# The last chunk's value projection moved ahead of its last rests, and the next-key scores ahead of the last low parts, in a fused attention and mixture-of-experts kernel

**Trace summary.** One profiled execution on the slowest core, in us unless ns is written; L12 is line 12 of the kernel. 1 busy time (PEld: TensorE's weight loads), 2 busy tenths in 40 slices (PEclk: granted clock), 3 DMA queues, 4 the chain that ended last, 5 costly groups with the idle time before them and its releaser, 6 DMA issues.

```text
span 585.9 us, 14110 instructions
## 1 busy us (share of the span) xinstructions
PE 512.5 (87%) x4378; PEld 387.8 (66%) x4379; DVE 389.1 (66%) x1017; ACT 347.9 (59%) x721; POOL 170.3 (29%) x231
## 2 busy tenths in 40 slices
PE   2998746996999997577999999999996799799996
PEld 1422125464999974266888878778875455799994
DVE  4599966463444437994999999999995482244434
ACT  6311038422555527885999999999995723355531
POOL 0277730055233330463021221111211027033330
PEclk9999977899999998995999999999999799799999
DMA  8990000002211118475744224224000001311105
GB/s 293 358 163 0 1 1 1 1 32 58 41 43 40 33 40 144 153 242 174 270 128 133 64 76 134 75 59 134 1 3 1 0 19 51 48 44 39 43 10 144
DMA packets 79501, 48.26 MB, mean 82 GB/s; under 512 B 11284, under 2 KB 75722, under 8 KB 79460
## 3 DMA queue, kind: packets, MB, share of 16 engines
q1 hardware_dynamic: 76968, 43.58, 27.2%
q0 software_dynamic: 2496, 4.22, 2.3%
HBM read 32.11 MB, written 16.58 MB: 83 GB/s over the span
## 4 chain that ended last, share of the span: by engine, by line
PE 63%; DVE 17%; issue 9%; ACT 8%; DMA 2%; POOL 1%; DVEq 0%; SPq 0%; ACTq 0%; POOLq 0%
PE PS L789 9%; PE PS L620 7%; PE PS L627 7%; PE PS L636 7%; PE PS L806 5%; PE PS L546 4%; PE PS L553 3%; DVE PS L935 3%; ACT xn L1321 3%; PE PS L746 3%; DVE arena L944 3%; PE PS L558 2%; PE PS L765 2%; PE PS L751 2%; PE PS L821 2%
## 5 line engine op out<-in xcount | busy, mean ns | idle before, releaser
L1450 ACT ACTIVATE xT<-PS,nmax 128x256 f32<-128x256 f32 x256 | 101.2, 486 | 12.1 <-DVE nmax L1225 10.9
L1221 DVE TENSOR_REDUCE mxs<-PS 128x4 f32<-128x1024 f32 x64 | 78.4, 1224 | 2.2
L1525 POOL DMA_INDIRECT token_out<-arena,slot_ids x46 | 45.2, 983 | 103.3 <-DVE arena L1100 103.3
L1384 ACT ACTIVATE arena<-PS 128x512 f32<-128x512 f32 x46 | 27.5, 597 | 75.7 <-PE PS L620 75.7
L1107 DVE TENSOR_TENSOR arena<-arena,PS 128x512 f32<-128x512 f32 x46 | 31.7, 688 | 59.3 <-PE PS L627 53.2
L1457 ACT COPY arena<-PS 128x512 f32<-128x512 f32 x128 | 70.6, 624 | 0.4 <-PE PS L789 0.4
L789 PE MATMUL PS<-C,xT 128*128 128x128 f32 x512 | 69.5, 279 | 1.1 <-ACT arena L1457 0.9
L789 PEld LDWEIGHTS PS<-C,xT 128*128 128x128 f32 x512 | 55.6, 142 | 5.9 <-ACT xT L1450 1.0
L1519 POOL DMA_INDIRECT slot_rows<-xn,slotu x32 | 31.1, 973 | 82.6 <-DVE slotu L1055 73.5
L1218 DVE COPY_PREDICATED PS<-msk,PS 128x512 f32<-128x512 uint8 x64 | 44.2, 690 | 12.7 <-POOL nsd_now L1562 6.8
L1510 POOL TENSOR_TENSOR arena<-arena 128x512 f32<-128x512 f32 x32 | 40.4, 1267 | 38.1 <-DVE arena L944 34.4
(11 more groups left out here) (152 smaller groups left out, 970.4 us busy)
## 6 DMA issues: line engine op xcount, KB each, us to landing
arena<-query_parts SPq DMA_DIRECT2D x96, 128.0 KB
query_parts<-arena SPq DMA_DIRECT2D x12, 384.0 KB, 3.2
w<-w_dram SPq DMA_DIRECT2D x2, 2048.0 KB, 14.0
arena<-key_parts SPq DMA_DIRECT2D x24, 128.0 KB
slot_rows<-crow SPq DMA_DIRECT2D x2, 1483.5 KB, 12.9
arena<-slot_rows SPq DMA_DIRECT2D x46, 64.5 KB, 1.9
w3t<-w_dram SPq DMA_DIRECT2D x8, 256.0 KB, 6.0
arena<-token_out SPq DMA_DIRECT2D x8, 256.0 KB, 4.1
```

The source lines that it names most:

```text
L1221: nc.vector.tensor_reduce(mxs[:, k % 2], main, AX_X, ALU.max).then_inc(s_max.sem, 1)
L1450: nc.scalar.activation(pr[:, k % 2, a], main[:, a], ACT.Exp, scale=SCALE, bias=nmax[:, (k // HG) % 2, h:h + 1]).then_inc(s_exp.sem, 1)
L1525: pool.indirect_dma_start(token_out[:, :], bass.IndirectOffsetOnAxis(ap=slot_ids[:, s:s + 1], axis=0), er[:, s], None, bounds_check=TOK - ...
```

**Timings so far.**

- median of 3 runs: 590.0 us (588.5 to 590.16)
- profiled execution, its own time: 588.02 us
- its span: 585.9 us
- mean granted TensorE clock: 0.95
- busy, share of the span: PE 87%, VectorE 66%, ScalarE 59%, GpSimd 29%
- chain that ended last, by engine: PE 63%, VectorE 17%, issue 9%, ScalarE 8%
- preparation of the second attention: about 234 to 267.6 us of the span

**Computes.**

```python
# x: (8, 256, 128) float32
x = x + attn_a(layernorm(x))     # gated linear recurrence
x = x + ffn(layernorm(x))        # shared expert + 1 of 8 experts per token
x = x + attn_b(layernorm(x))     # the part of this change
x = x + ffn(layernorm(x))

def attn_b(x):                   # 16 heads of 8, S = 256
    Q, K, V = heads(x @ Wq), heads(x @ Wk), heads(x @ Wv)
    term1 = einsum('bhqd,bhkd->bhqk', Q, K)
    term2 = einsum('bhqd,kd->bhqk', Q, r)          # r: sinusoid positions
    term3 = einsum('hd,bhkd->bhk', u, K)[:, :, None, :]
    term4 = einsum('hd,kd->hk', v, r)[None, :, None, :]
    scores = (term1 + term3 + _rel_shift(term2 + term4)) / sqrt(dk)
    return einsum('bhqk,bhkd->bqhd', softmax(scores), V) @ Wo + bo
```

**Change tried.** The last chunk's values go to the banks of chunk 2 (4 and 5 instead of 0 and 1). Their matmuls wait for chunk 2's values to be evicted, not for the last chunk's rests, and stand between the dots of chunks 1 and 2. TensorE now waits for the last rest just before the scores. ScalarE evicts the last values ahead of the last two middle parts. GpSimd copies the next-key scores of two tiles ahead of the last chunk's low parts LOW and UP, for which it waits for `nsd`. ScalarE waits for the last low part before attention unit 2, the first that writes over the rests.

```diff
@@ -303,6 +303,10 @@
             first = 4 * ((c + 1) % 2)
             return range(first, first + 4)
 
+        def value_banks(c):
+
+            return chunk_banks(min(c, NC - 2))[0:2]
+
         block = ctx.enter_context(nc.Block())
 
 
@@ -694,9 +698,12 @@
 
                 def values(c):
 
-                    pe.wait_ge(b_rest.sem, b_rest.item(4 * c + 3))
+                    if c == NC - 1:
+                        pe.wait_ge(b_tokv.sem, b_tokv.item(2 * c - 1))
+                    else:
+                        pe.wait_ge(b_rest.sem, b_rest.item(4 * c + 3))
                     for n in range(4 * c, 4 * c + 4):
-                        for ahead, bank in zip(range(2), chunk_banks(c)):
+                        for ahead, bank in zip(range(2), value_banks(c)):
                             ins = nc.tensor.matmul(PS[:, bank, n % 4 * D:(n % 4 + 1) * D],
                                                    xT[:, n * P + ahead:(n + 1) * P + ahead], W[:, W_BV:W_BV + D],
                                                    start=True, stop=True)
@@ -718,10 +725,12 @@
                     values(c - 2)
                     project_chunk(c)
                 values(NC - 2)
-                for c in range(NC - 1):
-                    dots(c)
-                dots(NC - 1)
+                dots(0)
+                dots(1)
                 values(NC - 1)
+                dots(2)
+                dots(3)
+                pe.wait_ge(b_rest.sem, b_rest.item(4 * NC - 1))
                 pe.wait_ge(b_tokv.sem, b_tokv.item(2 * NC - 1))
                 pe.wait_ge(b_nsd.sem, b_nsd.item(0))
 
@@ -1413,6 +1422,12 @@
                     act.wait_ge(b_rest.sem, b_rest.item(4 * c + t))
                     nc.scalar.copy(part(c, t, 1), rests[:, c % 2, t]).then_inc(b_mid.sem, 1)
 
+                def evict_values(c):
+                    act.wait_ge(b_tok.sem, b_tok.item(c))
+                    for bank, dst in zip(value_banks(c), (vals, vnext)):
+                        nc.scalar.copy(dst[:, 4 * c:4 * c + 4].rearrange("p n d -> p (n d)"), PS[:, bank])\
+                            .then_inc(b_tokv.sem, 1)
+
                 for c in range(NC + 1):
                     if c < NC:
                         query, other, key, low_ = chunk_banks(c)
@@ -1424,13 +1439,13 @@
                         if c >= 2:
                             act.wait_ge(b_prods.sem, b_prods.item(c - 2))
                         nc.scalar.copy(keyf[:, c % 2, 0:CH], PS[:, key]).then_inc(b_keyf.sem, 1)
+                    if c == NC:
+                        evict_values(c - 1)
                     if c > 0:
                         middle(c - 1, LOW)
                         middle(c - 1, UP)
-                        act.wait_ge(b_tok.sem, b_tok.item(c - 1))
-                        for bank, dst in zip(chunk_banks(c - 1), (vals, vnext)):
-                            nc.scalar.copy(dst[:, 4 * c - 4:4 * c].rearrange("p n d -> p (n d)"), PS[:, bank])\
-                                .then_inc(b_tokv.sem, 1)
+                    if 0 < c < NC:
+                        evict_values(c - 1)
                     if c < NC:
                         act.wait_ge(b_turned.sem, b_turned.item(2 * c))
                         nc.scalar.copy(part(c, LOW, 0), PS[:, low_]).then_inc(b_hi.sem, 1)
@@ -1471,8 +1486,11 @@
                         par = ((k - HG) // HG) % 2
                         nc.scalar.activation(esm[:, par, 1], esm[:, par, 0], ACT.Exp).then_inc(t_exp.sem, 1)
 
-                for k in range(4):
-                    act_unit(0, k, k)
+                act_unit(0, 0, 0)
+                act_unit(0, 1, 1)
+                act.wait_ge(b_low.sem, b_low.item(4 * NC - 1))
+                act_unit(0, 2, 2)
+                act_unit(0, 3, 3)
                 with act.Fori(0, UNITS // BODY - 1) as i:
                     for k in range(4, BODY + 4):
                         act_unit(i, k)
@@ -1537,8 +1555,17 @@
                              keyf[:, :, CH:CH + 1]):
                     nc.gpsimd.memset(edge, 0.0).then_inc(b_edge.sem, 1)
 
+                def next_scores(tile, par):
+
+                    nc.gpsimd.tensor_copy(nsd_now[:, par], nsd[:, bass.ds(tile, 1)].rearrange("p a h -> p (a h)"))\
+                        .then_inc(t_nsd.sem, 1)
+
                 for c in range(NC):
                     for t in range(4):
+                        if c == NC - 1 and t == LOW:
+                            pool.wait_ge(b_nsd.sem, b_nsd.item(0))
+                            for tile in range(2):
+                                next_scores(tile, tile)
                         pool.wait_ge(b_mid.sem, b_mid.item(4 * c + t))
                         nc.gpsimd.tensor_tensor(part(c, t, 2), rests[:, c % 2, t], part(c, t, 1), ALU.subtract)\
                             .then_inc(b_low.sem, 1)
@@ -1556,11 +1583,6 @@
                         ins = nc.gpsimd.tensor_copy(padded[:, par, j, :, 0:DH],
                                                     vals[:, bass.ds(b * QT + j, 1)].rearrange("p a (h d) -> p (a h) d", h=H))
                     ins.then_inc(b_vring.sem, 1)
-
-                def next_scores(tile, par):
-
-                    nc.gpsimd.tensor_copy(nsd_now[:, par], nsd[:, bass.ds(tile, 1)].rearrange("p a h -> p (a h)"))\
-                        .then_inc(t_nsd.sem, 1)
 
                 def finish_tile(tile, par):
 
@@ -1590,9 +1612,6 @@
                     pool.wait_ge(b_tokv.sem, b_tokv.item(2 * (b * QT // 4)))
                     pad_values(b, b)
                 pool.wait_ge(b_tokv.sem, b_tokv.item(2 * (NT // 4) - 1))
-                pool.wait_ge(b_nsd.sem, b_nsd.item(0))
-                for tile in range(2):
-                    next_scores(tile, tile)
                 tiles = BODY // HG
                 with pool.Fori(0, UNITS // BODY - 1) as i:
                     for j in range(tiles):
```

**After the run.** The kernel now needs 0.93% less time.

| | before | changed |
|---|---|---|
| median of 8 runs | 590.08 us (588.5 to 591.61) | 584.63 us (582.4 to 586.64) |
| profiled execution, its own time | 588.02 us | 584.25 us |
| its span | 585.9 us | 582.5 us |
| mean granted TensorE clock | 0.95 | 0.956 |

The ratio is 0.9907, with a 95% interval of 0.9887 to 0.9928: 5.5 us less, between 4.2 and 6.7 us. It lies inside the range of the prediction, near its lower end, and the gain is about twice the 2.8 us that were forecast.

What follows compares the result with a forecast made beforehand. No engine saturated: a hand-over chain from the last chunk's preparation into the attention loop was the bound. A 3.4 us earlier start, weighed against 0.9 us, gave 590.0 - 2.8 = 587.2 us, 8 in 10 between 584.4 and 590.0.

Steps and rivals of the forecast that it cites:

- the last values no longer wait for the last rest: Chunk 2's freed banks let TensorE run the values after two product groups, near 259.6, ending at 261.7 (2.05 us).
- the scores would start at 264.2 instead of 267.61: First attention scores on TensorE: values end 261.7, two product groups 263.7, VectorE 0.41 us and hand-over 0.1 us; 3.4 us earlier.
- nothing is added but one order: GpSimd's two copies go ahead of its last two low parts; its value ring comes about 1 us later, harmlessly.
- GpSimd's low parts are not what TensorE waits for: At the hand-over into the attention loop, GpSimd's low parts end at 266.05 and do not hold TensorE back.
- a full-clock gain of 3.4 us: At the start of the attention loop, with TensorE at full clock, scores start at 264.2 instead of 267.61.
- 1.0 us for a group of products: Four groups of TensorE's score products take 4.03 us; the two groups behind the values end at 263.7.
- its sum: Values, two further product groups, VectorE's 0.41 us and about 0.1 us of hand-over put the first scores at 264.2.
- the case of an early fall of the clock: TensorE's clock falls at 261 all the same; two last product groups take 4 us, scores start 266.7, 0.9 us gained.
- the 0.6 us that it was to take back: TensorE's possible clock fall before the first scores, weighed in, lowers the expected gain from 3.4 to 2.8 us.
- The way to a slower kernel: Thinner start into the loop keeps TensorE at half clock some ten microseconds longer: about 592 us; slower had chance 0.09.
- the loop keeps the gain: The attention loop keeps the 2.8 us, as its first stack is there and the second has slack: 587.2 us.

Runs made afterwards that it cites:

- the second comparison: The changed kernel run again unaltered, beside the kernel before on the chip of the follow-up runs: 585.62 us against 588.58 us, ratio 0.9931.

**Why the prediction was right in sign and short in size.**

**The main cause.** The first pick of the attention loop on VectorE needs two things, the first scores from TensorE and GpSimd's copies of the next-key scores. In the kernel before they came at 269.50 and 269.52. The change moves both. Counted from the values of chunk 2, which stand ahead of every edit, the scores start 3.9 us earlier and the pick comes 4.2 us earlier; 3.9 us of gain are there at the sixth pick of the loop, and 4.95 us in a second trace of the changed kernel. With the values moved alone the kernel took 590.26 us (ratio 1.001, 0.9984 to 1.0036), with the copies moved alone 588.68 us (ratio 0.9983, 0.9963 to 1.0002), beside 588.58 us before the change; with both it took 585.62 us on that chip (ratio 0.9931, 0.9904 to 0.9958). Neither half alone shows a gain that can be told from none, and their traces show the first pick where it was, to 0.25 us.

**What TensorE's part was made of.** The prediction said that the last values no longer wait for the last rest and that, at full clock, the scores would start at 264.2 instead of 267.61. They started at 264.01, so this step was right, to 0.2 us (to 0.5 us when both are counted from chunk 2's values). With the values moved ahead of the rest but behind all the next-key products (and the copies moved too), the pick came 1.2 us earlier than before the change, and the kernel took 587.99 us. The larger share, 3.0 us, comes from the place between the products. There the values start earlier, run at the granted clock of 1.00 and take 2.03 us; behind the products they run at 0.50, take 3.76 us, and ScalarE's copies of them are the last thing that the scores wait for. How much of the 3.0 us is the clock and how much the order was not measured apart; the two durations give 1.7 us for the clock as an estimate.

**The step that failed: GpSimd's copies as a cost only.** The prediction wrote of the two copies that "nothing is added but one order" and that GpSimd's low parts are not what TensorE waits for. Both are true, but the copies in their old place were a gate of the first pick, equal with the other to 0.02 us. With them left there and the values early, the scores were done at 266.04, VectorE started its pick at 270.68, when GpSimd's copies ended, and nothing came of the prediction's 3.4 us. The forecast held because the change moves the copies, not for a reason that it gave; to that extent it was luck. A start of TensorE that is 3.4 us earlier was booked as a gain of the kernel without asking what else its first reader waits for.

**The term that was mis-sized: the start, and what the clock takes back.** The prediction weighed a full-clock gain of 3.4 us with a case in which only 0.9 us is left, and came to 2.8 us. Measured were 5.5 us (4.2 to 6.7) in the first comparison, with medians of 590.08 and 584.63 us, and 4.1 us (2.5 to 5.7) in the second, with 588.58 and 585.62 us. Three terms were off. First, it took 1.0 us for a group of products from a row of 4.03 us for four, the last part of which ran at half clock; at full clock two groups took 1.86 us. That is 0.3 of the 0.5 us by which the scores' start, counted from chunk 2's values, is ahead of its sum. Second, the first scores themselves began at full clock and took 1.56 us instead of 1.89 (1.06 us in the second trace). Third, the case of an early fall of the clock did not occur: in both traces the values and all the products ran at full clock, and the clock fell in or behind the first scores. So the 0.6 us that it was to take back were not taken. The half-clock stretch of about 17 us before the change shrank to 10 and to 7 us.

**The way to a slower kernel did not occur.** It was that an earlier, thinner start keeps TensorE at half clock longer in the loop. The clock rose about 22.1 us behind the start of chunk 2's values before the change and 18.6 and 16.9 us behind it in the two traces after. From its sixth pick to its last maximum the loop then took 154.1 to 154.2 us, as before the change. That the loop keeps the gain was right.

**What stays open.** Whether the rest between the traces' 3.9 to 4.95 us and the 5.5 us of the first comparison is more than scatter was not settled; the second comparison gave 4.1 us. The place of chunk 2's values scatters by up to 3.2 us between traces, ahead of every edit, and no run shows why. Nor does one show what in the products made the clock fall: they were split into two halves, but their width and their kind were not varied.

**What to carry to other kernels.**

Before a wait is priced, list everything that the first instruction behind it needs and when each came. The profile names only the last, and here two came within 0.02 us, so neither half of the change showed a gain alone, and the two together gave 4.1 and 5.5 us in two comparisons. A transition between stages is also a place to look at the granted clock. Where two kinds of matmuls are free to run in either order, the order is worth a try: here the values between the products instead of behind them brought the first pick forward by 3.0 us, while the wait and the banks gave 1.2 us.

**What the runs showed of the hardware.**

The next-key products are matmuls with 16 columns each, and TensorE was busy with them without a gap (2.00 of 2.00 us in the window from 259 to 261 of the kernel before). In each of the three kernels that issued all four groups in a row (the kernel before, the one with the copies moved alone and the one with the values behind the products) the clock fell from 1.00 to 0.50 while they ran. The last values then took 3.76 to 3.79 us. In each of the three traces with the values between the groups (both of the changed kernel, and the one with the values moved alone) the values ran at 1.00 and took 2.03 us. So the clock fell here although TensorE's busy share was 1. Each of these kernels has one trace, the changed one two. The Trainium skill, "TensorE: Matmul & The Clock Gate", section "Part 1: The HAM clock gate", says of three measured kernels that K, the share of clock pulses that the gate lets through, was only ever half or full; the stretches here agree, with 0.50 and 1.00 wherever a window lies in one state.

The same program met the clock in two ways: its half-clock stretch at the start of the loop began 0.4 us after the first scores started in one trace and about 2 us after in the other, and lasted 10 and 7 us. The two traces are 1.1 us apart at the sixth pick. The same section of the Trainium skill says that the number of slow matmuls at a kernel's start differs from run to run of one kernel; the two traces show such a difference in the middle of one.
